# Convolution, shifted-window attention and MLP on 8 cores: q and k from float32r halves, odd k copied by ScalarE, new prologue and new order of work

## The chip, the cores and the metric

The kernel runs on all 8 cores of one Trainium2 chip. Each core computes 4 of the 32 images and exchanges nothing with the others. The metric is the device time of the slowest core in microseconds, 520.13 us in the median of 3 runs.

Engines: TensorE (PE, with its weight loads PEld), VectorE (DVE), ScalarE (ACT), GpSimd (POOL) and SyncE (SP), which only issues DMAs here. Each runs its own instruction stream in program order and waits for the others on semaphores.

## The reference, cut to what matters

```python
# x: 32 x 56 x 56 x 128, float32
x = depthwise_conv3x3(x, kernel without its centre) + x
y = layernorm(x) * w1 + b1
y = roll(y, (-3, -3))                      # shifted windows
win = 7x7 windows of y                     # 64 windows an image, 49 tokens each
q, k, v = win @ qkv_w.T                    # 8 heads of 16
attn = softmax(q @ k.T * 0.25 + bias(relative position, head) + mask)
x = x + roll(attn @ v @ proj_w.T + proj_b, (3, 3))
z = layernorm(x) * w2 + b2
return x + gelu(z @ fc1_w.T + fc1_b) @ fc2_w.T + fc2_b   # 128 -> 512 -> 128
```

The bias of the attention comes from a small network (169 relative positions, 256 hidden units) on coordinates that depend on four scalars through softplus, sigmoid and a power.

## The kernel before, in words

**Tiling.** Channels lie on the 128 partitions. A core's work is cut into 32 strips of 7 image rows, 392 tokens each, which are 8 windows of 49. The last strip of each image (strips 7, 15, 23, 31) crosses the wrap of the shift: its conv covers 504 columns in place of 392 and its last tap is written in two pieces (`pieces`, line 601), and it uses a second table with the edge mask.

**One strip.** VectorE does the conv as eight scalar_tensor_tensor instructions (`tap`, line 605, recorded at lines 616, 619 and 623), each waiting for the one before. TensorE takes the mean off (`centre_1`, 826), ScalarE squares (418), TensorE averages (`variance_1`, 830), ScalarE does Ln and Exp (422, 426), VectorE multiplies (`normalise_1`, 672, into y). `product_q` (833) and `product_k` (836) are fp32 matmuls, `product_v` (843) is 16 small ones per strip. ScalarE copies q (430) and the even heads of k (435), VectorE the odd heads of k (676). `scores` (809) fills PSUM banks 0 to 3 with 32 small products of two windows and a head pair. VectorE adds the table (`add_table`, 691) and takes the maxima of both halves (696, 700), GpSimd adds their negatives (`shift_0` 336, `shift_1` 341), ScalarE does exp (445, 449), VectorE sums and inverts (705 to 720), GpSimd multiplies (`probabilities_0` 346, `probabilities_1` 351). Four sets of four transposes (819) follow, two copies on ScalarE (453, 459), `prob_by_v` (876), a copy (465), the projection (883), the residual (725), the second norm (887, 469, 892, 473, 477, 730), fc1, gelu, fc2 (920 to 931), the residual (736) and a store.

**fc1 in halves.** z is kept as two float32r parts: `high_2` (481, ScalarE) rounds z, `low_2` (356, GpSimd) subtracts that from z. Each of the four blocks of fc1 is then three float32r matmuls: high weight by high z, low weight by high z, high weight by low z (896 to 916). The low half of fc1's weights is made once by GpSimd (332). A low half of the q and k weights is made as well (328), but `product_q` and `product_k` don't use it.

**Tables.** ScalarE needs one function table for Ln and Exp and another for Gelu and loads both once a strip (`gelu_set` 500, `log_exp_set` 503).

**Order.** Nothing plans at run time. Each engine has a function `step(t)` with a hand-written list of operations; `on(f, t - d)` emits `f` for strip t - d where that strip exists. So operations of several strips are interleaved on every engine. In TensorE's list centre_1 works on the newest strip and fc1 and fc2 on the one four behind it. `after(engine, semaphore, value)` is a wait that mostly frees a PSUM bank (`BANK`, line 37). x is loaded three strips deep (`IN`), on SP, and y_out is two deep.

**Prologue.** SP loads the inputs in the order of lines 274 to 281, stores the relative bias to DRAM, reads it back in seven overlapping pieces and copies it to the upper partitions (284 to 297). `offset_features` (541) computes the coordinates on VectorE with ScalarE's help (394, 396). TensorE does the bias products, the small network (779, 785), the fc1 biases (791), and eight fillers of 512 columns (798), then waits for the low weights and starts `centre_1` of strip 0. `attention_biases`, `late_biases` and `inner_table` sit inside the first strip's taps and its add_table. GpSimd adds the mask to the second table in four pieces, one each in steps 9 to 12 (`add_mask`, recorded at 259), between probabilities_0 of one strip and probabilities_1 of the same.

## Time and profile before

| | us |
|---|---|
| median of 3 runs | 520.13 |
| the runs | 519.21, 575.26, 520.13 |
| the profiled execution | 519.73 |
| its span on the slowest core (core 2) | 517.2 |
| spans of the 8 cores | 514.0 to 517.2 |
| mean granted clock of the cores | 0.983 to 0.993 |
| busy: TensorE, VectorE, ScalarE, GpSimd | 483.3, 449.0, 431.7, 261.6 |

Time is device time of the slowest core. The span goes from the first to the last instruction on that core. "Busy" is the time in which at least one instruction runs; matmuls are pipelined, so that one is shown longer than its distance to the next. Where a step is worked out below, starts are subtracted from each other.

### The profile page before, as it was taken

The page shows a single profiled execution, that of the slowest core. Times are in us where ns is not written, and L with a number is a line of the kernel's source. Part 1 is how long each engine was busy: PE and PEld are TensorE (multiplying, and loading weights), DVE is VectorE, ACT ScalarE, POOL GpSimd, SP SyncE. Part 2 cuts the span into 40 slices and gives each one's busy share as a digit, 9 for nine tenths or more (in the row PEclk, how much of TensorE's full clock was granted, in tenths as well). Part 3 has the DMA queues.
Part 4 walks back from the last instruction along what each step waited for, and adds up shares of the span by engine and source line. Part 5 has one row for each costly group of instructions (what it writes and reads, how often), then busy time and mean ns, then how long its engine had stood idle before and what let it go on. Part 6 is the DMA issues. An engine that isn't in the chain of part 4 may idle for free.

```text
span 517.2 us, 15545 instructions; the slowest of 8 cores (514.0 to 517.2 us)
## 1 busy us (share of the span) xinstructions
PE 483.3 (93%) x6756; PEld 347.0 (67%) x6756; DVE 449.0 (87%) x711; ACT 431.7 (83%) x686; POOL 261.6 (51%) x176
## 2 busy tenths in 40 slices
PE   1865799999999999999999999999999999999995
PEld 1543477777776777777776777777777677777653
DVE  4689999999999999999999999999999999976621
ACT  2233799889999999999999999999999999999864
POOL 2305665555456565555556555455545656444530
PEclk9998999999999999999999999999999999999998
DMA  7321222211122232221122222222112230000000
GB/s 193 121 88 61 62 74 62 78 46 47 64 79 77 77 91 77 78 75 41 46 73 78 77 90 78 77 79 65 32 61 77 79 120 3 19 17 18 17 17 31
DMA packets 18688, 34.16 MB, mean 66 GB/s; under 512 B 1803, under 2 KB 16830, under 8 KB 18622
## 3 DMA queue, kind: packets, MB, share of 16 engines
q1 hardware_dynamic: 18622, 33.19, 21.6%
q8 instruction: 53, 0.87, 0.7%
q14 instruction: 13, 0.11, 0.1%
HBM read 26.68 MB, written 6.43 MB: 64 GB/s over the span
## 4 chain that ended last, share of the span: by engine, by line
PE 85%; DVE 6%; issue 3%; ACT 2%; POOL 2%; DMA 1%; SPq 0%; POOLq 0%; ACTq 0%; DVEq 0%
PE ps_all L819 11%; PE ps_all L843 6%; PE ps_all L809 5%; PE ps_all L920 5%; PE ps_all L876 5%; PE ps_all L826 4%; PE ps_all L830 4%; PE ps_all L892 4%; PE ps_all L931 4%; PE ps_all L924 4%; PE ps_all L836 4%; PE ps_all L928 4%; PE ps_all L883 4%; PE ps_all L833 4%; PE ps_all L887 4%
## 5 line engine op out<-in xcount | busy, mean ns | idle before, releaser
L619 DVE SCALAR_TENSOR_TENSOR acc<-x_in,columns_sb,acc 128x392 f32<-128x392 f32 (+1 forms) x192 | 120.5, 643 | 0.2
L336 POOL TENSOR_TENSOR soft<-soft,neg_max 128x784 f32<-128x784 f32 x32 | 57.6, 1801 | 112.5 <-DVE neg_max L696 112.5
L346 POOL TENSOR_TENSOR prob<-soft,inv_den 128x784 f32<-128x784 f32 x32 | 55.0, 1719 | 41.2 <-DVE inv_den L710 41.2
L819 PE MATMUL ps_all<-late_sb,prob 128*128 128x128 f32 x512 | 68.3, 276 | 2.3 <-POOL prob L346 2.0
L819 PEld LDWEIGHTS ps_all<-late_sb,prob 128*128 128x128 f32 x512 | 57.1, 141 | 16.3 <-issue 5.5
L356 POOL TENSOR_TENSOR z_r<-z,z_r 128x392 fp32r<-128x392 f32 x32 | 32.8, 1024 | 67.8 <-ACT z_r L481 67.8
L341 POOL TENSOR_TENSOR soft<-soft,neg_max 128x784 f32<-128x784 f32 x32 | 57.3, 1790 | 13.4 <-DVE neg_max L700 13.4
L691 DVE TENSOR_TENSOR soft<-ps_all,table 128x1568 f32<-128x1568 f32 x32 | 57.3, 1790 | 6.3 <-PE ps_all L809 6.0
L351 POOL TENSOR_TENSOR prob<-soft,inv_den 128x784 f32<-128x784 f32 x32 | 48.4, 1511 | 0.2 <-DVE inv_den L720 0.2
L503 ACT ACT_TABLE_LOAD x32 | 41.1, 1283 | 0.6
L500 ACT ACT_TABLE_LOAD x32 | 41.1, 1283 | 0.6
L736 DVE SCALAR_TENSOR_TENSOR y_out<-ps_all,columns_sb,x 128x392 f32<-128x392 f32 x32 | 20.0, 626 | 23.2 <-PE ps_all L931 23.2
L843 PE MATMUL ps_all<-wv,y 128*49 128x64 f32 x1024 | 36.1, 224 | 3.1 <-DVE y L672 1.8
L843 PEld LDWEIGHTS ps_all<-wv,y 128*49 128x49 f32 x1024 | 32.2, 126 | 9.6 <-issue 6.5
L453 ACT ACTIVATE prob_t<-ps_all 128x784 f32<-128x784 f32 x32 | 26.4, 824 | 12.9 <-PE ps_all L819 12.9
L725 DVE SCALAR_TENSOR_TENSOR x<-ps_all,b_proj,x 128x392 f32<-128x392 f32 x32 | 20.0, 626 | 18.7 <-PE ps_all L883 18.0
L809 PE MATMUL ps_all<-k,q 32*49 32x98 f32 (+1 forms) x2048 | 33.0, 252 | 1.3 <-DVE y L672 1.3
L445 ACT ACTIVATE soft<-soft 128x784 f32<-128x784 f32 x32 | 27.4, 857 | 7.8 <-POOL soft L336 7.5
L826 PE MATMUL ps_all<-x,qkv_centre_sb 128*128 128x392 f32 x64 | 28.7, 532 | 5.3 <-DVE x L623 5.3
L705 DVE TENSOR_REDUCE den<-soft 128x16 f32<-128x784 f32 x32 | 31.0, 969 | 1.1 <-ACT soft L445 1.1
L700 DVE TENSOR_REDUCE neg_max<-soft 128x16 f32<-128x784 f32 x32 | 31.0, 970 | 1.0
L809 PEld LDWEIGHTS ps_all<-k,q 32*49 32x49 f32 (+1 forms) x2048 | 26.6, 118 | 7.1 <-issue 5.2
(137 smaller groups left out, 1231.3 us busy)
## 6 DMA issues: line engine op xcount, KB each, us to landing
x_in<-in_x SPq DMA_DIRECT2D x28, 756.0 KB, 5.0
out_y<-y_out SPq DMA_DIRECT2D x32, 196.0 KB, 4.9
x_in<-in_x SPq DMA_DIRECT2D x4, 924.0 KB, 5.5
late_sb<-in_late SPq DMA_DIRECT2D x1, 640.0 KB, 11.2
qkv_centre_sb<-in_qkv_centre SPq DMA_DIRECT2D x1, 256.0 KB, 7.0
wmask<-in_win_mask SPq DMA_DIRECT2D x1, 196.0 KB, 12.6
bias_q<-rel_rows SPq DMA_DIRECT2D x7, 10.7 KB
bias_q<-bias_q SPq DMA_DIRECT2D x1, 75.0 KB
```

Source lines behind the costliest of these rows:

```text
L336: pool.tensor_tensor(half_of_soft(n, 0), half_of_soft(n, 0), per_row(neg_max, 0), ALU.add)\
L341: pool.tensor_tensor(half_of_soft(n, 1), half_of_soft(n, 1), per_row(neg_max, 1), ALU.add)\
L346: pool.tensor_tensor(prob[:, n % 2, 0 * ROWS_H:1 * ROWS_H, 0:N], half_of_soft(n, 0), per_row(inv_den, 0), ALU.mult).then_inc(prob_ready[0], 1)
L351: pool.tensor_tensor(prob[:, n % 2, 1 * ROWS_H:2 * ROWS_H, 0:N], half_of_soft(n, 1), per_row(inv_den, 1), ALU.mult).then_inc(prob_ready[1], 1)
L500: act.preload_act_table_set("gelu_and_others")
L503: act.preload_act_table_set("natural_log_exp_and_others")
L619: return dve.scalar_tensor_tensor(out=sums, in0=src(dy, dx), scalar=scale, in1=sums, op0=ALU.mult, op1=ALU.add)
L691: dve.tensor_tensor(soft[:, n % SOFTS, :, :], all_scores(), table[:, int(n % PER == PER - 1), :, :], ALU.add).then_inc(biased, 1)
L809: ins = pe.matmul(ps_s[64 * e:64 * e + queries, g, p * 2 * N:(p + 1) * 2 * N], q[at, n % 2, w * N:w * N + queries], k[at, n % 2, w, :, :]. ...
L819: ins = pe.transpose(to[:, p * 128:(p + 1) * 128], prob[:, n % 2, m:m + 2, :].rearrange("q e k -> q (e k)"), ident)
L826: pe.matmul(ps("centre_1"), centre, strip_x0(n), start=True, stop=True).then_inc(xc1_mm, 1)
L843: ins = pe.matmul(bank("product_v")[64 * h:64 * h + N, w * 64:(w + 1) * 64], y[:, w * N:(w + 1) * N], wv[:, h, :], start=True, stop=True)
```

## The change

It does these things:

- `product_q` and `product_k` become three float32r matmuls each, from halves of the weights and of y. `high_1` (ScalarE) and `low_1` (GpSimd) make the halves of y, as high_2 and low_2 do for z. product_v still reads y.
- The odd heads of k are copied by ScalarE, in its list behind log_1 of the next strip, and no longer by VectorE.
- Every engine has a new `step` list, and the PSUM banks and the `after` waits that go with them are new.
- Prologue: ScalarE does the features ahead of the q, k and v weights; the fc1 weights move behind exponentials_0 of strip 0, their low half ahead of probabilities_0 of strip 0; the fc1 biases behind the scores of strip 0, and `late_biases` behind maxima_1 of strip 0. `late_sb` is loaded after the bias, not before. TensorE's fillers are 16 products of 128 columns at the start and sets of 4, 6, 8 and 4 ahead of operations of the first strips.
- GpSimd adds the four edge masks in steps 2 to 5 of its new list, each after low_2.
- SP issues a store ahead of the load eight strips later.

```diff
-FIRST_EDGE = 9
-WARMERS = 8
+FIRST_EDGE = 2
+WARMERS, SPARE, IDLE_BANK = 16, 7, 6
...
-BANK = {"centre_1": 3, "variance_1": 2, "product_q": 0, "product_k": 1, "product_v": 5, "transposes_0": 4,
-        "transposes_1": 6, "prob_by_v": 4, "projection": 5, "centre_2": 6, "variance_2": 2, "fc1_0": 0,
-        "fc1_1": 3, "fc1_2": 6, "fc1_3": 4, "fc2": 7}
+BANK = {"centre_1": 4, "variance_1": 1, "product_q": 2, "product_k": 0, "product_v": 5, "transposes_0": 6,
+        "transposes_1": 4, "prob_by_v": 0, "projection": 6, "centre_2": 3, "variance_2": 7, "fc1_0": 6,
+        "fc1_1": 4, "fc1_2": 7, "fc1_3": 7, "fc2": 5}
...
+        y_r = sb("y_r", [C, 2, TOK], F32R)
...
-            sp.dma_start(late_sb[:], late).then_inc(late_in, 16)
             load_x(2)
...
             sp.dma_start(bias_q[64:64 + N, :, :], bias_q[0:N, :, :]).then_inc(bias_up, 16)
+            sp.dma_start(late_sb[:], late).then_inc(late_in, 16)
...
-                on(load, t)
-                on(store, t - 9)
+                on(store, t - 74)
+                on(load, t - 66)
...
+            pool.wait_ge(feat_ready, 1)
             pool.memset(v[:], 0.0).then_inc(set_consts, 1)
             pool.memset(prob[:, :, :, N:], 0.0).then_inc(set_consts, 1)
-            pool.wait_ge(weights_hi, 2)
-            pool.tensor_tensor(wfc1_r[:, 1, :], wfc1[:], wfc1_r[:, 0, :].bitcast(F32), ALU.subtract).then_inc(weights_lo, 1)
+            pool.wait_ge(weights_hi, 1)
+            pool.tensor_tensor(wqk_r[:, 1, :], wqk[:], wqk_r[:, 0, :].bitcast(F32), ALU.subtract).then_inc(wqk_lo, 1)
...
+            def low_1(n):
+                pool.wait_ge(y_hi, n + 1)
+                pool.tensor_tensor(y_r[:, 1, :], y[:], y_r[:, 0, :].bitcast(F32), ALU.subtract).then_inc(y_lo, 1)
...
             def probabilities_0(n):
+                if n == 0:
+                    low_weights()
...
-                on(probabilities_1, t - 9)
-                on(low_2, t - 10)
-                on(shift_0, t - 8)
-                on(shift_1, t - 8)
-                on(probabilities_0, t - 8)
+                on(low_1, t - 1)
+                on(shift_0, t - 2)
+                on(shift_1, t - 2)
+                on(probabilities_0, t - 2)
+                on(probabilities_1, t - 2)
+                on(low_2, t - 3)
...
+            def high_1(n):
+                act.wait_ge(y_ready, n + 1)
+                act.activation(y_r[:, 0, :], y[:], ACT.Copy).then_inc(y_hi, 1)
...
+            def copy_k_odd(n):
+                act.activation(k[:, n % 2, :, 1, :], ps("product_k").rearrange("p (w k) -> p w k", k=N),
+                               ACT.Identity, scale=parity[:, 1:2], bias=b_k[:, 1:2]).then_inc(k_odd_ready, 1)
...
             def exponentials_0(n):
                 act.wait_ge(shifted[0], n + 1)
                 act.activation(half_of_soft(n, 0), half_of_soft(n, 0), ACT.Exp).then_inc(exp_ready[0], 1)
+                if n == 0:
+                    fc1_weights()
...
+                on(log_1, t - 3)
+                on(copy_k_odd, t - 4)
+                on(root_1, t - 3)
+                on(high_2, t - 6)
+                on(copy_prob_t_0, t - 5)
+                on(gelu_set, t - 6)
+                on(copy_prob_t_1, t - 5)
+                on(gelu_2, t - 6)
+                on(high_1, t - 3)
+                on(gelu_0, t - 6)
+                on(gelu_1, t - 6)
+                on(gelu_3, t - 6)
+                on(attention, t - 5)
+                on(log_exp_set, t - 5)
+                on(copy_v_even, t - 3)
+                on(exponentials_0, t - 4)
+                on(copy_q, t - 3)
+                on(square_2, t - 5)
+                on(exponentials_1, t - 4)
+                on(copy_k_even, t - 3)
+                on(square_1, t - 2)
+                on(log_2, t - 5)
+                on(root_2, t - 5)
...
-            def copy_k_odd(n):
-                dve.wait_ge(k_even_ready, n + 1)
-                dve.tensor_scalar(k[:, n % 2, :, 1, :], ps("product_k").rearrange("p (w k) -> p w k", k=N),
-                                  parity[:, 1:2], b_k[:, 1:2], ALU.mult, ALU.add).then_inc(k_odd_ready, 1)
...
+                on(normalise_2, t - 6)
+                on(inverses_1, t - 5)
+                on(tap_5, t - 2)
+                on(residual_2, t - 7)
+                on(normalise_1, t - 3)
+                on(tap_6, t - 2)
+                on(add_table, t - 4)
+                on(tap_7, t - 2)
+                on(maxima_0, t - 4)
+                on(tap_0, t - 1)
+                on(maxima_1, t - 4)
+                on(tap_1, t - 1)
+                on(residual_1, t - 5)
+                on(copy_v_odd, t - 3)
+                on(sums_0, t - 4)
+                on(tap_2, t - 1)
+                on(tap_3, t - 1)
+                on(inverses_0, t - 4)
+                on(tap_4, t - 1)
+                on(sums_1, t - 4)
...
+            def warm(times):
+                for _ in range(times):
+                    pe.matmul(ps_all[:, IDLE_BANK, 0:C], mean_w[:], mean_w[:], start=True, stop=True)
+
+            pe.wait_ge(set_consts, 1)
+            warm(WARMERS)
...
-            for _ in range(WARMERS):
-                pe.matmul(ps_all[:, 7, :], wfc1_r[:, 0, 0:C], wfc1_r[:, 0, :], start=True, stop=True)
-            pe.wait_ge(weights_lo, 2)
-            pe.wait_ge(biases_ready, 1)
+            pe.wait_ge(rel_ready, 1)
...
             def product_q(n):
-                pe.matmul(ps("product_q"), wqk[:, 0:C], y[:], start=True, stop=True).then_inc(q_mm, 1)
+                pe.wait_ge(y_hi, n + 1)
+                after(pe, biased, n)
+                pe.matmul(ps("product_q"), wqk_r[:, 0, 0:C], y_r[:, 0, :], start=True, stop=False)
+                pe.matmul(ps("product_q"), wqk_r[:, 1, 0:C], y_r[:, 0, :], start=False, stop=False)
+                pe.wait_ge(y_lo, n + 1)
+                pe.matmul(ps("product_q"), wqk_r[:, 0, 0:C], y_r[:, 1, :], start=False, stop=True).then_inc(q_mm, 1)
...
             def scores(n):
-                pe.wait_ge(q_ready, n + 1)
+                if n == 0:
+                    warm(4)
                 pe.wait_ge(k_odd_ready, n + 1)
-                after(pe, lnv2_ready, n - 1)
-                after(pe, y_ready, n + 2)
+                after(pe, z_ready, n - 1)
...
+                if n == 0:
+                    late_bias_products()
...
             def fc1_1(n):
+                after(pe, pt_ready[1], n + 2)
...
             def fc1_3(n):
-                pe.wait_ge(z_hi, n + 1)
+                pe.wait_ge(gelu_ready[2], n + 1)
...
+                on(transposes_3, t - 3)
+                on(fc1_2, t - 4)
+                on(fc1_0, t - 4)
+                on(fc1_1, t - 4)
+                on(fc1_3, t - 4)
+                on(prob_by_v, t - 3)
+                on(product_v, t - 1)
+                on(projection, t - 3)
+                on(product_q, t - 1)
+                on(product_k, t - 1)
+                on(centre_2, t - 3)
+                on(centre_1, t)
+                on(fc2_0, t - 4)
+                on(variance_2, t - 3)
+                on(fc2_1, t - 4)
+                on(variance_1, t)
+                on(fc2_2, t - 4)
+                on(fc2_3, t - 4)
+                on(transposes_0, t - 2)
+                on(transposes_1, t - 2)
+                on(scores, t - 1)
+                on(transposes_2, t - 2)
```

## Rows read from the trace of the kernel before

**Rows 1.** Busy time by windows: window, us; busy us and instructions of each engine, clock, DMA.

```profile
251.34:265.78 14.44, 14.40 (x212) 10.55 (x211) 13.46 (x21) 13.31 (x22) 7.87 (x6) 1.00 0.25 70
...
337.98:352.42 14.44, 14.40 (x212) 10.54 (x211) 13.80 (x22) 13.29 (x22) 7.98 (x6) 1.00 0.23 70
```

**Rows 2.** Timeline of TensorE over one strip: start us, duration us, line, shapes.

```profile
251.17 1.04 PE L819 MATMUL ps_all<-late_sb,prob 128*128 128x128 f32 x8
252.14 1.03 PE L809 MATMUL ps_all<-k,q 32*49 32x98 f32 x64
253.22 1.10 PE L843 MATMUL ps_all<-wv,y 128*49 128x64 f32 x32
254.25 1.09 PE L819 MATMUL ps_all<-late_sb,prob 128*128 128x128 f32 x8
255.10 0.43 PE L913 MATMUL ps_all<-z_r,wfc_r 128*128 128x392 f32 x1
255.36 0.34 PE L914 MATMUL ps_all<-z_r,wfc_r 128*128 128x392 f32 x1
...
257.14 0.34 PE L909 MATMUL ps_all<-z_r,wfc_r 128*128 128x392 f32 x1
257.41 0.92 PE L876 MATMUL ps_all<-prob_t,v 128*32 128x49 f32 x64
258.26 0.93 PE L920 MATMUL ps_all<-gelu,late_sb 128*128 128x392 f32 x2
...
260.34 0.82 PE L836 MATMUL ps_all<-y,wqk 128*128 128x392 f32 x2
261.00 0.82 PE L924 MATMUL ps_all<-gelu,late_sb 128*128 128x392 f32 x2
```

**Rows 3.** Timeline of ScalarE in the same strip.

```profile
253.04 0.53 ACT L481 ACTIVATE z_r<-z 128x392 fp32r<-128x392 f32 x1
253.59 1.28 ACT L500 ACT_TABLE_LOAD   x1
...
261.37 0.68 ACT L435 ACTIVATE k<-ps_all,b_k,columns_sb 128x392 f32<-128x392 f32 x1
261.94 0.85 ACT L449 ACTIVATE soft<-soft 128x784 f32<-128x784 f32 x1
```

**Rows 4.** Timelines of GpSimd and of VectorE about 62 to 65 us.

```profile
62.11 1.23 POOL L259 TENSOR_TENSOR table<-bias_q,wmask 128x392 f32<-128x392 f32 x1
63.30 1.83 POOL L351 TENSOR_TENSOR prob<-soft,inv_den 128x784 f32<-128x784 f32 x1
...
62.86 0.91 DVE L619 SCALAR_TENSOR_TENSOR acc<-x_in,columns_sb,acc 128x392 f32<-128x392 f32 x1
```

**Rows 5.** Timeline of the prologue and the fill, chosen operations.

```profile
11.20 3.51 POOL L329 MEMSET v<- 128x4096 f32 x1
11.28 0.39 DVE L577 SCALAR_TENSOR_TENSOR feat<-feat,sc 2x169 f32<-2x169 f32 x1 [3.71 <-ACT feat L396]
...
18.73 0.61 DVE L623 SCALAR_TENSOR_TENSOR x<-x_in,columns_sb,acc 128x392 f32<-128x392 f32 x1
...
21.41 1.51 PE L826 MATMUL ps_all<-x,qkv_centre_sb 128*128 128x392 f32 x2
...
38.00 1.79 DVE L691 TENSOR_TENSOR soft<-ps_all,table 128x1568 f32<-128x1568 f32 x1
...
51.04 1.79 DVE L691 TENSOR_TENSOR soft<-ps_all,table 128x1568 f32<-128x1568 f32 x1 [0.32 <-PE ps_all L809]
```

**Rows 6.** Groups by line and form: busy us, mean ns of one, idle before.

```profile
L619 DVE SCALAR_TENSOR_TENSOR acc<-x_in,columns_sb,acc 128x392 f32<-128x392 f32 x168 | 102.9, 626 | 0.2
...
L676 DVE TENSOR_SCALAR k<-ps_all,columns_sb,b_k 128x392 f32<-128x392 f32 x32 | 19.2, 600 | 0.1
...
L619 DVE SCALAR_TENSOR_TENSOR acc<-x_in,columns_sb,acc 128x504 f32<-128x504 f32 x24 | 18.2, 758 | 0.0
```

**Rows 7.** DMA issues: count, KB, median us from issue to landing.

```profile
late_sb<-in_late SPq DMA_DIRECT2D x1, 640.0 KB, 11.2
```

199 lines of the change are left out of this document (88 added, 111 removed).

## The prediction

> **What bounds the kernel now.** I read four views: the page for the totals, the busy time by windows, the timeline of one strip, and the timeline of the first 65 us. The profiled execution took 519.73 us, 2.5 us more than its span of 517.2 and 0.4 us under the median of the runs shown (520.13). By windows [rows 1] one strip takes 14.44 us and TensorE is busy in 14.40 of them at full granted clock (1.00, so 2.4 GHz); VectorE is busy 13.46, ScalarE 13.31, GpSimd 7.87. So TensorE sets the pace, strip after strip (some 28 of the 32 at this period), with about 1 us of room on the two engines behind it. The rest is fill and tail: the conv of strip 0 ends at 19.3 us, its first matmul starts at 21.41, its scores meet the table at 38.00, those of strip 1 at 51.04 [rows 5].
>
> **1. q and k from halves.** Removed: two fp32 products of 128x392, 0.66 us each from start to start (260.34 and 261.00 in [rows 2]), 1.32 us. Added: six float32r matmuls. The twelve of fc1 take 255.10 to 257.41, 2.31 us. The first takes 0.26 to its successor and the last 0.27, which leaves 0.178 for each of the ten between: a change of kind costs 0.09 [rows 2]. Six take 6 x 0.178 + 0.17 = 1.24 us, so TensorE gains only 0.08 us a strip. If a change of kind cost nothing here the gain would be 0.25, the other end. TensorE's own sum becomes 14.36 (low end 14.19).
>
> **2. Two more operations on ScalarE.** high_1 is like high_2, 0.53 us [rows 3]. The odd half of k is like the even half: 0.68 long, 0.57 to its successor (261.37 to 261.94 in [rows 3]). ScalarE's 13.31 busy [rows 1] hold three ends of 0.05 that stand open before waits; without them the instructions follow each other in 13.16. With 0.53 and 0.57 more that is 14.26: ScalarE goes from 1.1 us of room to 0.1 and stands level with TensorE. VectorE loses 0.60 [rows 6], 13.46 to 12.87; GpSimd gains low_1, some 1.0 us like low_2 (half of a 784-column product, [rows 4], is 0.75, the low end), to 8.9. For the odd copy the Trainium skill, page "ScalarE: Activation LUTs", section "Rules for kernel authors", speaks against the edit: adding and multiplying belong on VectorE. The trace agrees, 0.60 against 0.68 a copy. By the formula in its section "What ACT_TABLE_LOAD costs" the copy, with two pointer operands, would take 186 + 2 x 93 + 0.833 x 392 = 699 ns, an estimate from that page; with it the sum would grow by 0.02.
>
> **3. The loops through the new order.** I lay the durations of [rows 2] along the new TensorE order, with transposes_3 of a step at 0: fc1 0.43 to 2.74, prob_by_v to 3.59, v to 4.63, projection to 5.39, q to 6.01, k to 6.63, then centre_2, centre_1, fc2_0, variance_2, fc2_1, variance_1 (starts at 9.93), fc2_2, fc2_3 at 0.66 each to 11.91, two sets of transposes to 12.88, scores to 13.91, transposes_2 to 14.33. A result is usable 0.04 us after the end in the row: 0.86 after the start of a 392-column product, 1.09 after that of eight transposes. Four loops:
> - Transposes, +1.09 copy_prob_t_0, +0.79 table load, +1.30 copy_prob_t_1 (1.28 for the load, [rows 3]), +0.87 it is done and fc1_1 may start, +0.53 fc1_3, +0.62 prob_by_v, and 9.17 from there to the next transposes: 14.37.
> - The same through gelu_2, which now has to free the bank for fc1_3: 14.34.
> - variance_1, log_1, once through ScalarE to square_1 and variance_1, with one wait for the transposes: 14.29.
> - scores(n) wait for odd k, which stands behind log_1(n+1): done at 12.1, scores stand at 12.88, 0.8 us of room. They also wait for z (11.3), which holds nothing.
>
> So the loops lie between 14.29 and 14.37 and none has 0.15 us to spare against TensorE. I take 14.40 for the period, 0.035 less than before, times 28: **-1.0 us**. Low end 14.2 (-6.5), high end, where small slips add, 14.6 (+4.6).
>
> **4. VectorE against GpSimd.** In [rows 4] a tap that starts at 62.86 takes 0.91 us instead of 0.62: it stood still until the GpSimd product that began before it ended at 63.34. The next GpSimd product was ready as well, but the tap went first (to 63.77), and the product took 1.83 instead of 1.50. That agrees with the Trainium skill, page "SBUF — State Buffer", section "Who interferes with whom": a VectorE instruction with two SBUF inputs and a GpSimd instruction that reads SBUF exclude each other, and the first to start keeps the port. The present order has almost no tap beside a GpSimd product. In the new one, high_1 ends at about 16.8 on the scale of part 3, low_1 runs to 17.87, and tap_0 comes at 17.35: it waits 0.5. Then shift_0 (18.4 to 19.9) holds tap_1 from 19.3: 0.6. tap_6 waits 0.5 for probabilities_1. residual_1 ends at 21.0, and centre_2 wants it at 21.05. With 12.87 of work VectorE so comes to about 14.4 and just holds the period, as long as a waiting tap goes first.
> Strips 7, 15, 23 and 31 have taps of 504 columns, 0.758 instead of 0.626 [rows 6], and a last tap in two pieces, together some 1.1 us more. Before, VectorE took part of it out of its room: 13.80 busy in such a step and the period unchanged [rows 1]. Now there is no room: I take 0.7 us for three of them (the fourth lies in the tail), **+2.0 us** (0 to 3.3).
> The four edge tables on GpSimd (1.23 us each) each held a tap by 0.3 in the first strips [rows 4]. They now follow low_2 and run against tap_7: **0** (-1.2 to +2, for two taps held 0.25 longer in each of four strips).
>
> **5. The prologue.** VectorE sat idle 3.71 us until ScalarE's Exp, then wrote the features at 11.28 [rows 5]. With Ln and Exp put ahead of the weights, VectorE goes on at 7.8: 3.5 us earlier. The conv of strip 0, eight taps of 0.63 and 0.3 for the attention biases, then ends at about 13.5 and not at 19.3, since the taps of strip 1 that stood in between come later. TensorE needs the low half of wqk at about 13.3 (two memsets on GpSimd, 3.51 [rows 5] and 0.9, now after the features, then 0.7), no longer that of fc1, and the eight fillers of 512 columns before centre_1 are gone. The first centre_1 starts at 13.6: 7.8 us earlier. Of the fillers added, 16 stand before anything is ready; the sets of 4, 6, 8 and 4, 128 columns and 0.66 x 128/392 = 0.22 us each, stand ahead of operations that wait anyway, and cost 0, or up to 1.5 us in all at half clock.
> Further along the chain of strip 0: y at 17.9, low_1 until 19.6, q and k until 20.7, centre_1 of strip 1 at 22.0, odd k 25.5, scores 26.6, inner table on VectorE 27.3 to 30.5, add_table at 30.55 and not 38.00: 7.4 us. From there the new order gives something back: exponentials_0 of strip 0 stands ahead of q of strip 1 on ScalarE, with fc1_weights behind it (two activations, at most 0.86 us each as the 784-column one [rows 3]). late_sb goes out last on SP, at about 19, and took 11.2 us to land [rows 7], so by 30.3; TensorE waits for it after the scores of strip 0, up to 3.7 us, hidden because strip 1 waits for ScalarE until 38 anyway. I find the second add_table at 44.3 against 51.04, -6.7, and the step after it 0.3 longer than before. Term: **-6.4 us** (-4 to -8.5). In the loop SP now issues a store ahead of the load of strip n+8; that load waits for a conv that ends later than the store's data, and its strip is read 16 us on: nothing.
>
> **6. Tail.** The same chain of one strip with the same operations: **0** (-1 to +1.5).
>
> **Sum.** -1.0 + 2.0 + 0 - 6.4 + 0 = -5.4 on 519.73 is 514.3; against the median, 514.5 us, 1% faster. What a measurement can tell from no change is 2%, 10.4 us.
>
> **Rivals.**
> - A, faster: the period falls to 14.25, near ScalarE's sum, and the long strips cost 1 us in all: 28 x 0.15 = 4.2 and 1.0 less than my terms, 509; 506.5 with the low end of the prologue. For it: the 0.09 gaps are seen at fc1 alone. Against: loop one needs no gap to stand at 14.2.
> - B, ScalarE sets the pace at 14.6, TensorE waiting for square_1, q or copy_prob_t: 28 x 0.2 = 5.6 more, 520. For it: 0.1 us of room over 24 instructions. Against: the sum itself.
> - C, slower: a tie between a tap and a GpSimd product goes to GpSimd. If shift_0 starts at 17.87 ahead of the waiting tap_0, that tap ends at 19.9 and not 18.4, maxima_1 and tap_1 follow, residual_1 ends at 22.0 and centre_2 waits 1 us. It decides once residual_1 is more than 0.1 us late. With a part taken up by the new phase I count 0.7 us a strip: 28 x 0.7 = 19.6, 534. For it: no room on VectorE. Against: the tie in [rows 4] went to the tap.
> - D: fill time isn't worth what the first strips show, because strips 2 to 5 wait for loads or the edge table: 520. It lies within B's size.
>
> **How the numbers follow.** Forecast 0.48 (510 to 518 by itself), A 0.22, B and D 0.18, C 0.12. The range 506.5 to 526 leaves out the lowest part of A and most of C, together under 2 in 10. Faster by over 2% (under 509.7) is most of A and a little of the forecast, 0.22; slower (over 530.5) is most of C, 0.10; within it 0.68.
>
> **What would show it.** The first centre_1 at 13 to 15 us; add_table of strip 0 near 30.5, of strip 1 near 44.3; six float32r matmuls in 1.24 us; a strip of 14.3 to 14.5 us with ScalarE busy over 14.1; taps of over 1 us in every strip; the steps with the long taps longer by 0.5 or more. A period above 14.6 or under 14.25, or an add_table of strip 1 outside 42.5 to 47, would prove a step wrong.

## The result, and the profile after

The kernel after takes 513.68 us in the median of 4 runs (513.63 to 513.9), beside 519.23 for the kernel before on the same chip: a ratio of 0.9894, 95% interval 0.9881 to 0.9907, so 1.1% faster and within 2%. Here and below, medians and ratios leave out the executions in which the cores of one die ran slower, as the one of 575.26 us of the kernel before did. The profiled execution took 513.9 us with a span of 512.1, 5.1 less than before; the other 0.7 of the 5.8 lies outside the span.

I cut both spans at the starts of `add_table` (line 691 before, [rows 5], and 721 now), on the slowest core of each:

| stretch | before | after | saved | forecast |
|---|---|---|---|---|
| to add_table of strip 0 | 38.00 | 34.65 | 3.35 | 7.4 |
| to add_table of strip 2, from there | 26.30 | 28.50 | -2.20 | -1.0 |
| strip 2 to strip 6 (edge masks, order) | 58.98 | 57.44 | 1.54 | 0.1 |
| strip 6 to strip 30 | 346.50 | 345.25 | 1.25 | 0.8 less 2.0 |
| strip 30 to 31, and behind it | 47.42 | 46.26 | 1.16 | 0 |

The saving at strip 2 is 1.15 us where I had 6.4. So the sum came out right out of terms of which the largest was wrong. The slowest core is not the same one in both: in the median of the eight cores the saving is 4.1 us at strip 0 (38.10 to 33.98) and 2.0 at strip 2 (64.47 to 62.43), still a third of the forecast. The steady step is 14.35 us, 0.085 below that of before.

Busy time by windows of the kernel after: two stretches of the first strips, a normal strip, and one with the long taps (columns as in [rows 1]).

```profile
14.00:22.00 8.00, 6.59 (x20) 4.66 (x20) 6.28 (x11) 2.15 (x4) 0.85 (x1) 0.50 0.12 26
...
34.65:49.71 15.06, 8.57 (x96) 6.24 (x97) 13.55 (x20) 7.09 (x12) 9.89 (x6) 0.77 0.16 51
...
264.35:278.70 14.35, 14.35 (x213) 10.76 (x214) 14.08 (x20) 14.02 (x24) 9.42 (x7) 1.00 0.21 70
321.75:336.70 14.95, 14.82 (x216) 10.94 (x217) 14.82 (x21) 14.58 (x24) 9.84 (x7) 1.00 0.21 69
```

Against [rows 1], VectorE went from 13.46 to 14.08 busy although it lost an operation, ScalarE from 13.31 to 14.02, GpSimd from 7.87 to 9.42. Three engines now stand within 0.35 us of the period. The strip with the long taps, 14.44 before, takes 14.95, and the next one 14.03. The granted clock is 0.50 (1.2 GHz) from 14 to 22 us and 0.77 in the mean between the first two add_tables; between the same two it was 0.87 before.

TensorE in a steady strip of the kernel after, timeline:

```profile
266.08 0.34 PE L958 MATMUL ps_all<-z_r,wfc_r 128*128 128x392 f32 x1
266.41 0.44 PE L964 MATMUL ps_all<-z_r,wfc_r 128*128 128x392 f32 x1
...
269.56 0.93 PE L943 MATMUL ps_all<-attn,late_sb 128*128 128x392 f32 x2
270.02 0.65 PE L875 MATMUL ps_all<-y_r,wqk_r 128*128 128x392 f32 x1
270.50 0.34 PE L876 MATMUL ps_all<-y_r,wqk_r 128*128 128x392 f32 x1
...
271.22 0.34 PE L883 MATMUL ps_all<-y_r,wqk_r 128*128 128x392 f32 x1
271.40 0.82 PE L947 MATMUL ps_all<-x,qkv_centre_sb 128*128 128x392 f32 x2
```

From the start of the projection (L943) to that of centre_2 (L947) it is 1.84 us; five of the six new products take 0.18 each, the first overlaps the projection and takes 0.48. Between L958 and L964, the first product of fc1_1, there are 0.33 us instead of 0.18: it waits 0.15 for `copy_prob_t_1`. L964 itself then shows 0.10 more to its successor (0.28) than its neighbours, so the wait costs 0.25 a strip in all. That is the loop that I named first. Its ScalarE side:

```profile
263.39 0.83 ACT L481 ACTIVATE prob_t<-ps_all 128x784 f32<-128x784 f32 x1 [0.19 <-PE ps_all L858]
264.24 1.28 ACT L536 ACT_TABLE_LOAD   x1
265.53 0.83 ACT L487 ACTIVATE prob_t<-ps_all 128x784 f32<-128x784 f32 x1
```

From transposes_0 (262.32) to the wait of fc1_1 are 4.09 us, from there to the next transposes_0 (276.66) 10.25: 14.34.

VectorE and GpSimd in the same strip:

```profile
267.33 1.04 POOL L344 TENSOR_TENSOR y_r<-y,y_r 128x392 fp32r<-128x392 f32 x1 [2.20 <-ACT y_r L446]
268.33 1.82 POOL L348 TENSOR_TENSOR soft<-soft,neg_max 128x784 f32<-128x784 f32 x1
...
267.48 1.32 DVE L654 SCALAR_TENSOR_TENSOR acc<-x_in,columns_sb 128x392 f32<-128x392 f32 x1
```

tap_0 (L654) starts while low_1 (L344) runs, and ends at 268.80 instead of 268.1. shift_0 (L348) was ready behind low_1, and it is shift_0 that shows 1.82 us: the tap went first, as in [rows 4]. By the Trainium skill, page "SBUF — State Buffer", section "Who interferes with whom", the instruction that comes first keeps the port; this trace agrees for the one that runs and shows besides that the VectorE instruction that waits goes ahead of GpSimd's next.

The prologue of the slowest core after, chosen rows, TensorE first and then VectorE (L806 are fillers):

```profile
14.74 1.65 PE L866 MATMUL ps_all<-x,qkv_centre_sb 128*128 128x392 f32 x2 [0.78 <-DVE x L661]
17.05 1.67 PE L870 MATMUL ps_all<-sq,mean_w 128*128 128x392 f32 x2 [0.67 <-ACT sq L434]
18.52 3.62 PE L806 MATMUL ps_all<-mean_w 128*128 128x128 f32 x16
...
44.14 1.67 PE L870 MATMUL ps_all<-sq,mean_w 128*128 128x392 f32 x2 [4.23 <-ACT sq L434]
46.14 1.94 PE L858 MATMUL ps_all<-late_sb,prob 128*128 128x128 f32 x8 [0.33 <-POOL prob L360]
48.01 1.59 PE L848 MATMUL ps_all<-k,q 32*49 32x98 f32 x64
...
19.95 0.57 DVE L705 TENSOR_TENSOR y<-ps_all,rstd 128x392 f32<-128x392 f32 x1 [1.50 <-ACT rstd L442]
29.63 0.57 DVE L705 TENSOR_TENSOR y<-ps_all,rstd 128x392 f32<-128x392 f32 x1 [2.60 <-ACT rstd L442]
30.65 3.96 DVE L263 TENSOR_TENSOR table<-bias_q,wmask 128x392 f32<-128x392 f32 x4
34.65 1.79 DVE L721 TENSOR_TENSOR soft<-ps_all,table 128x1568 f32<-128x1568 f32 x1
49.71 1.79 DVE L721 TENSOR_TENSOR soft<-ps_all,table 128x1568 f32<-128x1568 f32 x1 [0.34 <-PE ps_all L848]
```

Three things are to be seen. centre_1 and variance_1 of strip 0 take 1.65 and 1.67, the lengths at half clock (0.82 and 0.93 later on). VectorE, idle for 2.60 us in front of `normalise_1` of strip 1, makes the inner table only behind it: it ends at 34.6. And in the second step variance_1, transposes and scores run at half clock again, after 4.23 us without work: 1.67, 1.94 and 1.59.

The step between the first two add_tables is 15.06. All eight cores of this execution take 14.8 to 15.1 there; in other kernels below, some cores of one execution take 13.43 and others about 15. The time is that of the slowest.

### The profile page after: what moved, and what is told of

The parts are those of the page before. It is cut to its first block, busy times and chain, and to the rows that moved or that the text cites. A ratio compares the mean times of both kernels' runs of the same rounds, so it can differ in the third digit from the quotient of the medians.

```text
span 512.1 us, 15883 instructions; the slowest of 8 cores (510.1 to 512.1 us)
## 1 busy us (share of the span) xinstructions
PE 488.2 (95%) x6916; PEld 364.0 (71%) x6916; DVE 462.8 (90%) x679; ACT 456.7 (89%) x750; POOL 312.6 (61%) x208
## 4 chain that ended last, share of the span: by engine, by line
PE 76%; DVE 15%; issue 3%; POOL 3%; DMA 1%; ACT 1%; POOLq 0%; SPq 0%; ACTq 0%; DVEq 0%
PE ps_all L858 10%; PE ps_all L891 5%; PE ps_all L848 5%; PE ps_all L943 4%; PE ps_all L937 4%; DVE acc L657 4%; PE ps_all L870 4%; PE ps_all L866 4%; PE ps_all L991 4%; PE ps_all L947 3%; PE ps_all L951 3%; PE ps_all L1002 3%; PE ps_all L995 3%; PE ps_all L998 3%; DVE soft L721 2%
## 5 line engine op out<-in xcount | busy, mean ns | idle before, releaser
L657 DVE SCALAR_TENSOR_TENSOR acc<-x_in,columns_sb,acc 128x392 f32<-128x392 f32 (+1 forms) x192 | 134.6, 701 | 1.6
L360 POOL TENSOR_TENSOR prob<-soft,inv_den 128x784 f32<-128x784 f32 x32 | 56.7, 1770 | 75.0 <-DVE inv_den L742 75.0
L344 POOL TENSOR_TENSOR y_r<-y,y_r 128x392 fp32r<-128x392 f32 x32 | 34.0, 1062 | 76.8 <-ACT y_r L446 76.8
L365 POOL TENSOR_TENSOR prob<-soft,inv_den 128x784 f32<-128x784 f32 x32 | 55.4, 1731 | 13.8 <-DVE inv_den L752 13.8
L348 POOL TENSOR_TENSOR soft<-soft,neg_max 128x784 f32<-128x784 f32 x32 | 58.0, 1811 | 7.6 <-DVE neg_max L726 7.6
L353 POOL TENSOR_TENSOR soft<-soft,neg_max 128x784 f32<-128x784 f32 x32 | 57.9, 1808 | 0.0
L370 POOL TENSOR_TENSOR z_r<-z,z_r 128x392 fp32r<-128x392 f32 x32 | 42.1, 1317 | 10.7 <-ACT z_r L509 10.7
L654 DVE SCALAR_TENSOR_TENSOR acc<-x_in,columns_sb 128x392 f32<-128x392 f32 (+1 forms) x32 | 37.4, 1170 | 0.7 <-DMA x_in<-in_x 0.7
L870 PE MATMUL ps_all<-sq,mean_w 128*128 128x392 f32 x64 | 28.2, 524 | 6.3 <-ACT sq L434 6.3
L737 DVE TENSOR_REDUCE den<-soft 128x16 f32<-128x784 f32 x32 | 31.0, 970 | 1.5 <-ACT soft L471 0.6
L891 PEld LDWEIGHTS ps_all<-wv,y 128*49 128x49 f32 x1024 | 30.6, 124 | 2.4 <-issue 0.2
L759 DVE SCALAR_TENSOR_TENSOR x<-ps_all,b_proj,x 128x392 f32<-128x392 f32 x32 | 20.0, 624 | 13.5 <-PE ps_all L943 13.4
L747 DVE TENSOR_REDUCE den<-soft 128x16 f32<-128x784 f32 x32 | 30.8, 963 | 1.2 <-ACT soft L477 1.2
L937 PEld LDWEIGHTS ps_all<-prob_t,v 128*32 128x32 f32 x2048 | 25.1, 110 | 9.2 <-issue 8.0
```

Source lines behind the costliest of these rows:

```text
L348: pool.tensor_tensor(half_of_soft(n, 0), half_of_soft(n, 0), per_row(neg_max, 0), ALU.add)\
L353: pool.tensor_tensor(half_of_soft(n, 1), half_of_soft(n, 1), per_row(neg_max, 1), ALU.add)\
L360: pool.tensor_tensor(prob[:, n % 2, 0 * ROWS_H:1 * ROWS_H, 0:N], half_of_soft(n, 0), per_row(inv_den, 0), ALU.mult).then_inc(prob_ready[0], 1)
L365: pool.tensor_tensor(prob[:, n % 2, 1 * ROWS_H:2 * ROWS_H, 0:N], half_of_soft(n, 1), per_row(inv_den, 1), ALU.mult).then_inc(prob_ready[1], 1)
L370: pool.tensor_tensor(z_r[:, 1, :], z[:], z_r[:, 0, :].bitcast(F32), ALU.subtract).then_inc(z_lo, 1)
L657: return dve.scalar_tensor_tensor(out=sums, in0=src(dy, dx), scalar=scale, in1=sums, op0=ALU.mult, op1=ALU.add)
```

## The experiments

Each kernel is timed beside the kernel before on the same chip, and the ratio is to that; chips differ between experiments, and the kernel before took 519.2 to 519.7 us on them. 513.68 is the time of the kernel after. The periods and steps are those of the slowest core of one profiled execution of each kernel.

**Halves alone: q and k in fp32 again (`e4_qk_fp32`).** The new order without high_1 and low_1:

```diff
-                on(low_1, t - 1)
-                on(high_1, t - 3)
-                pe.matmul(ps("product_q"), wqk_r[:, 0, 0:C], y_r[:, 0, :], start=True, stop=False)
-                pe.matmul(ps("product_q"), wqk_r[:, 1, 0:C], y_r[:, 0, :], start=False, stop=False)
-                pe.wait_ge(y_lo, n + 1)
-                pe.matmul(ps("product_q"), wqk_r[:, 0, 0:C], y_r[:, 1, :], start=False, stop=True).then_inc(q_mm, 1)
+                pe.matmul(ps("product_q"), wqk[:, 0:C], y[:], start=True, stop=True).then_inc(q_mm, 1)
```

> The changed kernel, with q and k again one fp32 product each from y, and high_1 and low_1 gone; the order and all else stay. Theory (TensorE's own sum sets the pace of 14.35 us a strip): the period rises by the 0.08 us that the halves saved, to 14.43, and since VectorE no longer waits for low_1 the steps before the long strips stretch less: 513.7 + 28 x 0.08 - 0.5 = 515.4 us. Rival (VectorE's waits behind GpSimd, or ScalarE, set the pace): the period falls under 14.35, as VectorE is rid of a wait of 0.7 us and ScalarE of 0.43 us of work: 512 us or less.

Measured: 519.84 us, ratio 1.0011 (0.9998 to 1.0025). The period is 14.59, 0.24 longer than after, where 0.08 was expected: neither theory. Its TensorE timeline:

```profile
272.49 0.93 PE L936 MATMUL ps_all<-attn,late_sb 128*128 128x392 f32 x2
273.25 0.82 PE L873 MATMUL ps_all<-y,wqk 128*128 128x392 f32 x2
273.91 0.82 PE L876 MATMUL ps_all<-y,wqk 128*128 128x392 f32 x2
274.56 0.82 PE L940 MATMUL ps_all<-x,qkv_centre_sb 128*128 128x392 f32 x2
```

Projection to centre_2: 2.07 us, against 1.84 with halves. The halves save 0.23 a strip and not 0.08. The projection shows 0.76 to its successor here, where the successor is of its own kind: the 0.10 over 0.66 is no cost of a change of kind. What the rows with it have in common is the place: the projection here and fc2_0 in the kernel before (258.26 in [rows 2], 0.93 long, 0.76 to its successor, both fp32) are the first wide product behind a set of small ones, and L964 above is the first one behind a wait. Where float32r gives way to fp32 with neither of these, at centre_2 of the kernel after, the step is 0.18 like the others. And the rest of the change (the order, with the odd copy on ScalarE) makes the period 0.15 longer than before (14.59 against 14.44); the wait ahead of fc1_1 is in this kernel too.

**The third product (`e6_no_low_y`).** low_1 and the product of the high weight with low y are left out, so q and k are less precise.

> The changed kernel without the product with the low half of y in q and k (it leaves out that part of the sum) and without low_1. TensorE has 0.36 us a strip less, VectorE is rid of its wait for low_1. Theory (ScalarE stands level with TensorE, and the loops through both at 14.29 us): the period stops at 14.20 to 14.30, 509.5 to 512.5 us. Rival (TensorE alone sets the pace): 13.99 a strip, 513.7 - 28 x 0.36 = 503.6 us.

Measured: 509.85 us, 0.9817 (0.9796 to 0.9838); period 14.25, inside the theory's range. TensorE's own work fell by 0.36, the period by 0.10. But what takes over is neither ScalarE nor a loop through it, as the timeline shows: centre_2 (L943) now waits 0.33 us for residual_1 (L758), which itself waited for the projection (L939).

```profile
267.22 0.93 PE L939 MATMUL ps_all<-attn,late_sb 128*128 128x392 f32 x2
...
268.19 0.63 DVE L758 SCALAR_TENSOR_TENSOR x<-ps_all,b_proj,x 128x392 f32<-128x392 f32 x1 [0.63 <-PE ps_all L939]
...
268.87 0.30 PEld L943 LDWEIGHTS ps_all<-x,qkv_centre_sb 128*128 128x128 f32 x2 [0.33 <-DVE x L758]
```

The six products cover the residual almost exactly, so fewer of them buy little: centre_2 starts 0.16 later than behind the last product, and shows 0.10 more to its successor (0.76), 0.26 of the 0.36.

**ScalarE's room (`e7_act_plus`).** One more copy of 392 columns a strip, into a buffer that nobody reads.

```diff
                 act.activation(y_r[:, 0, :], y[:], ACT.Copy).then_inc(y_hi, 1)
+                act.activation(spare_sb[:], y[:], ACT.Copy)
```

> The changed kernel with one more copy of y on ScalarE behind high_1, 0.43 us to its successor, into a buffer that nobody reads. Theory (ScalarE has some 0.1 us of room in a strip): the period rises by 0.25 to 0.4, 520 to 525 us. Rival (TensorE sets the pace alone and ScalarE has room): within 1 us of 513.7.

Measured: 518.89 us, 0.9989 (0.9978 to 1.0000), a little below the expected range. The period is 14.53: 0.18 more for a copy that adds 0.42 from start to start. In the trace variance_1 now waits for square_1, by 0.05 to 0.1 us, so ScalarE takes part in setting the pace, and had some 0.24 us of room before (0.42 less 0.18) and not 0.1.

**The odd copy of k back on VectorE (`e5_k_odd_dve`).** Behind sums_1, with a wait of the scores that keeps the bank safe:

```diff
-                on(copy_k_odd, t - 4)
+                on(copy_k_odd_v, t - 3)
+                after(pe, lnv1_ready, n + 2)
```

> The changed kernel, with the odd half of k copied by VectorE again, at the end of its step, behind sums_1. Theory (VectorE has no room left, 14.08 of 14.35 us busy with its waits): 0.60 us more brings it to 14.68, the period goes to 14.6 to 14.8 and the time to 519 to 526 us. Rival (the copy needn't have moved, VectorE's waits give way): within 1 us of 513.7.

Measured: 519.05 us, 0.9994 (0.9984 to 1.0004). The total lies in the expected range, but the period is 14.45, only 0.10 longer. The other difference is at the long taps: each such step takes 15.21 and the next one 14.44, with nothing given back. In this order the copy is 5.4 us better on ScalarE, 0.60 against 0.68 notwithstanding. The added wait (scores behind log_1) costs nothing by the trace. TensorE in the step with the long taps, transposes_0 and _1, scores, transposes_2:

```profile
337.95 1.04 PE L863 MATMUL ps_all<-late_sb,prob 128*128 128x128 f32 x8
338.92 1.03 PE L853 MATMUL ps_all<-k,q 32*49 32x98 f32 x64
340.68 1.09 PE L863 MATMUL ps_all<-late_sb,prob 128*128 128x128 f32 x8 [0.72 <-POOL prob L365]
```

The scores start 0.97 behind the transposes, as in the kernel after; it is transposes_2 that waits, 0.72 us here and 0.18 in a normal strip, for GpSimd's probabilities_1, which waits for inverses_1 of VectorE. VectorE is busy for 15.07 of the 15.20 us of this step. So it is VectorE's own work, the copy in it, that makes the period and the long steps longer.

**Fillers left out (`e1_no_fillers`).** The sets ahead of centre_1, product_v and scores are gone from the kernel after; the 16 at the start and those behind the bias products stay.

```diff
-                if 0 < n < 3:
-                    warm(6)
-                if n < 2:
-                    warm(8)
-                if n == 0:
-                    warm(4)
```

> The changed kernel without the fillers inside the first strips (8 before v of strips 0 and 1, 6 before centre_1 of strips 1 and 2, 4 before the scores of strip 0); the 16 and 4 ahead stay. Theory (in the first strips TensorE runs at half clock, so that the fillers hold v up by 1.5 us and centre_1 by 1.3 and win nothing before 45 us): add_table of strip 0 comes 1 to 2 us earlier than 34.65, the time falls by 1 to 2 us, to 512. Rival (the fillers keep the clock up and pay for themselves): the strips up to 50 us come later and the time rises by 1 to 2 us.

Measured: 513.43 us, 0.9876 (0.9853 to 0.9899): neither theory, and no gain or loss that can be told from nothing against 513.68. The first add_table of the slowest core is 0.9 earlier, since v no longer stands behind fillers that end 1.6 us after y was ready (19.95 and 18.52 in the rows above, with their lengths). The two steps behind it give 0.24 back: at strip 2 it is 0.6 ahead.

**The inner table earlier (`e2_table_early`).** VectorE makes it ahead of normalise_1 of strip 1, in its idle time:

```diff
             def normalise_1(n):
+                if n == 1:
+                    inner_table()
             def add_table(n):
                 if n == 0:
-                    inner_table()
```

> The changed kernel with the four instructions of the inner table ahead of normalise_1 of strip 1, where VectorE stands idle for 2.6 us, and no longer ahead of add_table. Theory (the chain of strip 0 ends at VectorE's table, 30.65 to 34.6): add_table of strip 0 at 32.0 to 32.6 and the whole 2 us shorter, 511.7. Rival (the first strips wait for ScalarE and TensorE anyway, the gain is taken back by strip 2): under 0.5 us.

Measured: 511.72 us, 0.9843 (0.982 to 0.9867), 2.0 below the kernel after. The first add_table stands at 30.49, 4.2 us ahead of 34.65. That is 0.06 from my forecast for it, but by another way: the scores ended at 29.3, where I had them at 26.6, and the table was begun at 26.2 and not at 27.3. But the two steps behind it take 15.06 and 15.07 on the slowest core, and 1.6 of the 4.2 are lost there.

**The first steps filled (`e3_fill`, `e11_fill8`).** On top of that, fc1_weights goes ahead of exponentials_0 of strip 0 on ScalarE, and TensorE gets 16 fillers ahead of variance_1 of strip 2, or 8:

```diff
+                if n == 2:
+                    warm(16)
                 pe.wait_ge(sq1_ready, n + 1)
```

> The version before with two more edits: fc1_weights ahead of the wait for shift_0 of strip 0 on ScalarE, which stands idle there for 4.7 us, and 16 fillers ahead of variance_1 of strip 2, where TensorE stands idle for 4.2 us and then runs at half clock. Theory: 1.4 us from the first, and 1.3 us from variance_1, transposes and scores at full clock before add_table of strip 1: the step from add_table of strip 0 to that of strip 1 falls from 15.06 to 12.5 or so, and with the table's 2 us the time is 509.2. Rival (other waits take their place): 511 or more.

> As e3_fill, with 8 fillers of 128 columns ahead of variance_1 of strip 2 and not 16. In e3_fill the 16 ran from 36.86 to about 40.6 us and square_1 was ready at 39.1. Theory: variance_1 of strip 2 starts at 39.2 and not 40.4, the granted clock stays full, and 1.0 to 1.3 us come off: add_table of strip 1 at 43.7, 508.5 in all. Rival (the clock falls again for want of the other fillers, and the products up to the scores of strip 1 take their length at half clock): add_table of strip 1 at 45 or later, 509.7 to 511.5.

Measured: 509.69 us, 0.9806 (0.9785 to 0.9827), with 16, and 511.14, 0.9828 (0.9808 to 0.9848), with 8. The step of 12.5 that was expected with 16 came on no core, and with 8 the rival came, in the time and on the slowest core (add_table of strip 1 at 45.48). With 16 the step is 14.54 on the slowest core and 13.42 or 13.43 on the other seven; with 8 it is 13.4 on five cores and 14.5 to 14.9 on three. These two windows of the kernel with 8, of core 0 (step of 14.81) and of core 1 (13.43), show what differs; the column behind GpSimd is the clock:

```profile
core 0: us, PE busy (x) PEld busy (x) DVE busy (x) ACT busy (x) POOL busy (x), PEclk, DMA share, GB/s
40.00:45.00 5.00, 3.17 (x30) 2.25 (x38) 4.75 (x8) 1.95 (x5) 4.18 (x3) 0.74 0.00 0
...
core 1: us, PE busy (x) PEld busy (x) DVE busy (x) ACT busy (x) POOL busy (x), PEclk, DMA share, GB/s
40.00:45.00 5.00, 3.21 (x81) 2.54 (x80) 4.93 (x7) 2.50 (x5) 4.98 (x3) 1.00 0.01 3
```

Core 2 of the kernel with 16, the one with the step of 14.54, kept the full clock. Its rows (GpSimd, VectorE), and then those of core 4 (13.43):

```profile
43.34 1.22 POOL L263 TENSOR_TENSOR table<-bias_q,wmask 128x392 f32<-128x392 f32 x1
...
43.38 1.61 DVE L657 SCALAR_TENSOR_TENSOR acc<-x_in,columns_sb,acc 128x392 f32<-128x392 f32 x1
...
43.37 1.56 POOL L263 TENSOR_TENSOR table<-bias_q,wmask 128x392 f32<-128x392 f32 x1
...
42.96 0.87 DVE L657 SCALAR_TENSOR_TENSOR acc<-x_in,columns_sb,acc 128x392 f32<-128x392 f32 x1
```

On core 2 TensorE came to variance_1 0.43 us later (40.43, after fillers that ended 1.3 us behind square_1), and so did normalise_1 and the tap ahead of add_table. The edge mask on GpSimd had begun 0.04 us before that tap, and the tap stood still until it ended: add_table at 44.92. On core 4 the tap came first, the mask waited (1.56), and add_table stands at 43.83. A delay of 0.43 became 1.1. Of e3_fill's two edits beyond e2_table_early, fc1_weights and the fillers, neither was tried alone.

**The first products at full clock (`e12_fill_start`).** On top of e3_fill, 3 more fillers ahead of centre_1 of strip 0 and 1 ahead of its variance_1:

```diff
             ins.then_inc(rel_mm, 1)
-            warm(4)
+            warm(7)
...
+                if n == 0:
+                    warm(1)
```

> As e3_fill, with 3 more fillers of 128 columns ahead of centre_1 of strip 0 (7 and not 4) and 1 ahead of its variance_1. In e3_fill the granted clock is 0.50 to 0.53 from 14 to 22 us, so centre_1 and variance_1 of strip 0 take 1.64 and 1.67 us instead of 0.82 and 0.93, and the 8 fillers ahead of v end 0.7 us after y is ready. Theory (TensorE's gaps before these products are what keeps the clock down): it is full by 16 us, variance_1 takes 0.93, v starts at 19.5 and not 21.2, add_table of strip 0 is at 29.0 to 29.6 and the whole 508.2 to 509.0. Rival (the fillers themselves hold centre_1, or something other than these gaps keeps the clock at 0.5): centre_1 at 14.2 or later, v at 21 or later, 509.7 to 510.5.

Measured: 509.05 us, 0.9797 (0.9777 to 0.9816), the fastest kernel of the study. Windows and rows of its slowest core:

```profile
14.00:22.00 8.00, 7.56 (x65) 6.14 (x64) 6.12 (x11) 2.32 (x5) 0.79 (x1) 0.80 0.13 28
31.33:44.76 13.43, 11.88 (x171) 10.50 (x170) 13.27 (x21) 7.50 (x13) 9.84 (x7) 1.00 0.19 59
```

```profile
15.67 1.51 PE L867 MATMUL ps_all<-x,qkv_centre_sb 128*128 128x392 f32 x2
...
17.85 0.93 PE L875 MATMUL ps_all<-sq,mean_w 128*128 128x392 f32 x2 [0.38 <-ACT sq L434]
...
42.70 1.06 PE L859 MATMUL ps_all<-late_sb,prob 128*128 128x128 f32 x8 [1.55 <-POOL prob L360]
```

It falls between the theories. The clock rises earlier (0.80 against 0.52 in e3_fill) and variance_1 takes 0.93, but centre_1 starts late, so the first add_table is at 29.3 to 31.3, no better on the slowest core. The gain is in the next step: 13.43 on all eight cores, where e3_fill had one of 14.54; that is one profiled execution of each, though the highest of the four times fell as well, from 510.45 to 509.35. From the start of the transposes to add_table it is 2.06 us (42.70 to 44.76), where the kernel after takes 3.57 (46.14 to 49.71): that is the 1.5 us of a step at half clock, and it came with the 16 fillers of e3_fill.

**The edge masks (`e9_before_no_edge`, `e10_after_no_edge`).** No mask is added, and the edge strips use the inner table, so that their output is another one:

```diff
-                    add_mask(pool, 1, t - FIRST_EDGE).then_inc(edge_table_ready, 1)
+                    pass
-                if n == PER - 1:
-                    dve.wait_ge(edge_table_ready, PAIRS)
-                                  table[:, int(n % PER == PER - 1), :, :], ALU.add).then_inc(biased, 1)
+                                  table[:, 0, :, :], ALU.add).then_inc(biased, 1)
```

> The kernel before without its four edge masks: GpSimd adds no mask, and strips 7, 15, 23 and 31 use the inner table, so that part of the computation is changed. In the trace of before the steps of add_table from strip 2 to strip 6 take 58.98 us, 1.24 more than four periods of 14.435. Theory (the four additions of 1.23 us cost it, each holding probabilities_1 of its strip): 57.7 to 57.9 here, and about 1.2 us less in all, 518.4. Rival (these steps are long because the pipeline is still filling, whatever GpSimd does): 58.8 to 59.0 and no change in all, 519.6.

> The kernel after without its four edge masks, changed in the same way. Its steps from strip 2 to strip 6 take 57.44 us, which is four periods of 14.35 and 0.04. Theory (behind low_2 the additions are hidden): 57.3 to 57.5 here, 513.5 to 513.9 in all. Rival (they cost each conv something that the fill pays for elsewhere): 56.9 or less, 513.1 or less.

add_table of strips 2 and 6 in the kernel before, and then in the same without masks:

```profile
64.30 1.79 DVE L691 TENSOR_TENSOR soft<-ps_all,table 128x1568 f32<-128x1568 f32 x1
...
123.28 1.79 DVE L691 TENSOR_TENSOR soft<-ps_all,table 128x1568 f32<-128x1568 f32 x1 [0.20 <-PE ps_all L809]
```

```profile
66.09 1.78 DVE L689 TENSOR_TENSOR soft<-ps_all,table 128x1568 f32<-128x1568 f32 x1
...
123.67 1.79 DVE L689 TENSOR_TENSOR soft<-ps_all,table 128x1568 f32<-128x1568 f32 x1 [0.20 <-PE ps_all L807]
```

58.98 against 57.58: 1.40 us, the same within 0.05 on all eight cores. Without masks in the kernel after the stretch takes 57.43 against 57.44. So the place of the masks is worth 1.4 us from there on, less 0.15 that the step before it is longer without them (13.42 on every core, against 13.26 or 13.27). In [rows 4] the mask runs from 62.11 to 63.34 and probabilities_1 stands behind it; without masks it follows probabilities_0 at once. Two strips on, in the kernel before:

```profile
91.65 1.51 POOL L351 TENSOR_TENSOR prob<-soft,inv_den 128x784 f32<-128x784 f32 x1
92.13 1.45 DVE L619 SCALAR_TENSOR_TENSOR acc<-x_in,columns_sb,acc 128x392 f32<-128x392 f32 x1
```

The tap ahead of normalise_2 ran into the probabilities_1 that the mask had put back, and took 1.45 and not 0.62 (1.30 and 1.64 in the strips beside it, 0.62 in this strip without masks). normalise_2 and add_table came late by it, and ScalarE stood idle 0.80 us for z ahead of high_2, where it does not without masks.

The total of e9 is 519.09, ratio 0.9991 (0.998 to 1.0003), 0.5 us less than the kernel before on that chip and not the 1.2 that were expected. The rest went at both ends: its slowest core came to strip 2 at 66.09 where the others stood at 62.8 to 64.5, and on five of its cores the tail took 34.1 to 34.5 us, where one of eight does in the kernel before (see the tail below). e10: 514.34, 0.9896 (0.9881 to 0.9911), the same ratio as the kernel after.

**The tail (`e8_before_tail`).** Eight fillers ahead of fc1_3 of the last strip in the kernel before.

> The kernel before, with 8 fillers of 128 columns ahead of fc1_3 of the last strip, where TensorE stands idle for 1.75 us. Theory (the changed kernel's tail is 1.2 us shorter because fc1 and fc2 of the last strip stay at full clock): the fillers keep the clock, fc1 of the last strip shows 0.34 us a matmul and no 0.53, and the time falls by 1.0 to 1.5 us to 518.4. Rival (the order of the tail is what made it shorter): no change, or up to 0.3 us slower.

The same product of fc1 in the tail: in the kernel before on its slowest core (core 2) and on core 0, and in this one on its slowest:

```profile
509.08 0.53 PE L902 MATMUL ps_all<-z_r,wfc_r 128*128 128x392 f32 x1
...
509.48 0.34 PE L902 MATMUL ps_all<-z_r,wfc_r 128*128 128x392 f32 x1
```

```profile
509.37 0.34 PE L902 MATMUL ps_all<-z_r,wfc_r 128*128 128x392 f32 x1
```

From the last add_table to the end it took 34.25 before, 32.66 here, 33.06 in the kernel after, whose last fc1 runs at 0.34 as well. But the 34.25 is that of core 2 alone, whose granted clock was 0.86 from 505 to 510 us and 0.75 to 514; the other seven cores of the kernel before kept 1.00 and took 32.65 to 32.71, without fillers. So the fillers shorten no tail that keeps its clock; they can only keep cores from losing it. Six of 16 cores lost it without them (one in the kernel before, five in e9, which has the same tail), none of eight here and none in the kernel after. Timed: 519.03 against 519.54, 0.9989 (0.9978 to 1.0000), 0.5 us less where 1.0 to 1.5 were expected. At full clock the tail of the kernel after is 0.35 us longer than that of the kernel before.

## Why the prediction came out, and where it did not

514.5 was forecast and 513.68 measured, in the likeliest case's range. (The terms, -5.4 us, give 514.3 on the profiled 519.73 and 514.7 on the median of 520.13; 514.5 is neither.) Its terms stood less well, and that the total is so near is luck: the prologue gave 5 us less than its term, and the edge masks, the period, the long taps and the tail 5 us more than theirs, part of it by steps that were not in the forecast.

- **q and k.** "A change of kind costs 0.09" failed: e4_qk_fp32 puts the gain of the halves at 0.23 a strip, near the other end I had named (0.25). Of the two gaps that I read beside fc1, one stands behind the transposes and the other ahead of prob_by_v, where wide and small products meet, not kinds alone.
- **The loops.** The first loop, 14.37, measures 14.34 to 14.35; it is what the wait of fc1_1 shows. So it is this loop that sets the period, and TensorE's own work, which I had level with it at 14.36, is 14.35 less the 0.25 of that wait, 14.10. What I did not see is that without the halves the new order would have made the period 0.15 longer than before (e4_qk_fp32): a gain three times as large as forecast, and a cost of the order that I had not laid. ScalarE's 14.26 was too high, 14.02 busy and 0.24 of room by e7_act_plus. Term: -1.0 forecast, 24 x 0.085 = -2.0 measured from strip 6 to 30.
- **VectorE and GpSimd.** The waits came where they were laid but not in size (tap_0 1.32, tap_1 0.98 and tap_6 0.73 against 0.62: 0.70, 0.36 and 0.11 us for 0.5, 0.6 and 0.5), VectorE at 14.08 for 14.4. The tie went to the tap, so rival C fell. "Almost no tap beside a GpSimd product" in the kernel before was misread: three of the four GpSimd products of a strip take 1.72 to 1.80 us there in the mean and only probabilities_1 1.51, so they did meet taps; it was the products that waited. The long taps cost 0.60 in their step, as forecast in kind, but 0.32 comes back in the next one: 0.28 and not 0.7 each. There are four such steps and not three (the taps of strip 31 fall in the step to strip 29), 1.1 us and not 2.0. The argument that "now there is no room" held for one step and not for two.
- **Edge masks.** The step "0" failed. I counted 0.3 us for a tap that each mask holds, as in the first of them in [rows 4], and not that the old order put probabilities_1 behind each mask, so that it ran into the tap ahead of normalise_2 and held it for 0.7 to 1.0 in the three others: 1.4 us from strip 2 to 6 (e9_before_no_edge).
- **The prologue.** -6.4 failed; it is -1.15 at strip 2, and the 49.71 of strip 1 lies outside the 42.5 to 47 that I had set. Two steps of the chain were wrong. First, "inner table on VectorE 27.3 to 30.5": by VectorE's order it stands behind normalise_1 of strip 1, which came at 29.63; e2_table_early takes that out, and finds the add_table at 30.49 (in part by luck: the scores end 2.7 us later than I had them). Secondly, I laid durations at full clock along a chain that has gaps, and took the half clock for "up to 1.5 us in all". It costs some 0.8 each at centre_1 and variance_1 of strip 0, and 1.5 in the step to strip 1. With both mended and fc1_weights moved (e12_fill_start) the second and third add_tables stand at 44.76 and 58.26 on the slowest core; the forecast was 44.3 and 57.9.
- **Tail.** 0 failed for the time: 1.2 us between the slowest cores. It is the clock of one core of the kernel before; between cores at full clock the tail is 0.35 longer, inside the -1 to +1.5 that I gave.

Rival A's period of 14.25 and B's 14.6 did not come; D, that fill time isn't worth what the first strips show, was half true: of the 3.35 us gained at strip 0 on the slowest core 1.15 were left at strip 2, and 2.5 of the 4.2 by which e2_table_early is ahead of the kernel after.

Open: what decides which cores lose the clock in the tail, or in the step to strip 1, in one execution of one program; and what fc1_weights and the 16 fillers of e3_fill are worth apart.

## What to carry to other kernels

Lay a chain of the prologue with the durations of the clock that its gaps will grant, not with those of the steady state, and look at every core: fillers are worth something where they bridge the last gap ahead of products on the chain, and nothing where they stand behind the time at which the data is ready. When an operation is moved, count what stood behind it on its own engine, not only what it collides with. And when a forecast is a sum of terms of both signs, check it at the cuts between them: here the total was right to 0.8 us with a term off by 5.

## What was not expected of the hardware

One program, in one execution, had cores on either side of the clock's fall: with 8 fillers the step to strip 1 took 13.4 us on five cores and 14.5 to 14.9 on three, with a granted clock of 1.00 against 0.74 in the same window for the two shown. In the tail one core of the kernel before lost the clock and took 34.25 us for what the seven others did in 32.7, and the time was that core's. The 0.10 us beside a change of kind is no cost of the change: it stands as well between the fp32 projection and the fp32 q of e4_qk_fp32 (0.76 and not 0.66), and elsewhere at the first wide product behind small ones or behind a wait. And in the rows shown a VectorE instruction that is held by a GpSimd one goes ahead of the next GpSimd instruction although that is ready too (62.86 and 63.30 in [rows 4], 267.48 and 268.33 here).
